# Projections of two graph layers as three rounded products in place of fp32 ones

## The diff under test

For the first 15 runs of layers 3 and 4, ScalarE writes both halves of the sum rounded (`outT_hi`), VectorE subtracts that from PSUM to give the low part (`outT_lo`), and the projection is three rounded products per half. The weights are split once a layer by VectorE (`split_w`), at pair 5 of runs 0 and 8. The last run's projection stays in fp32, and its sum is copied as before.

```diff
@@ project
+                pe.wait_ge(w_ready, 2 + r // CHUNKS)
...
+                    if r == RUNS - 1:
+                        for half in range(DH):
+                            last = pe.matmul(last_banks[t][:, 0:D], outT[:, half, at], w3[:, half, :],
+                                             start=half == 0, stop=half == DH - 1)
+                        last.then_inc(last_projected, 1)
+                        continue
+                    rows = rows_bank[t // 2][:, t % 2 * D:(t % 2 + 1) * D]
                     for half in range(DH):
-                        rows = last_banks[t][:, 0:D] if r == RUNS - 1 else rows_bank[t // 2][:, t % 2 * D:(t % 2 + 1) * D]
-                        last = pe.matmul(rows, outT[:, half, t * P:(t + 1) * P], w[:, half, :],
-                                         start=half == 0, stop=half == DH - 1)
+                        pe.matmul(rows, outT_hi[:, half, at], w_hi[:, half, :], start=half == 0, stop=False)
+                        pe.matmul(rows, outT_hi[:, half, at], w_lo[:, half, :], start=False, stop=False)
+                        last = pe.matmul(rows, outT_lo[:, half, at], w_hi[:, half, :], start=False, stop=half == DH - 1)
@@ ScalarE
+            def keep_out_hi(r):
+                act.wait_ge(multiplied3, PAIRS * (r + 1))
+                act.wait_ge(projected if r else out_back, r if r else CHUNKS)
+                for half in range(DH):
+                    act.activation(in_row_order(outT_hi[:, half, :]), by_squares(out_bank3[r % 2][half]), ACT.Copy)\
+                       .then_inc(outT_hi_ready, 1)
...
                     if pair == 1:
-                        keep_out(act, copy, 0, CHUNKS + r - 1)
+                        if r:
+                            keep_out_hi(r - 1)
+                        else:
+                            keep_out(act, copy, 0, CHUNKS - 1)
@@ VectorE
+            def keep_out_lo(r):
+                for half in range(DH):
+                    dve.wait_ge(outT_hi_ready, DH * r + half + 1)
+                    dve.tensor_tensor(in_row_order(outT_lo[:, half, :]), by_squares(out_bank3[r % 2][half]),
+                                      in_row_order(outT_hi[:, half, :].bitcast(F32)), ALU.subtract)\
+                       .then_inc(outT_ready[half], 1)
+
+            def split_w(k):
+                if k == 0:
+                    dve.wait_ge(w_ready, 1)
+                else:
+                    dve.wait_ge(late_loaded, 16 * LATE_LOADS)
+                    dve.wait_ge(projected, CHUNKS)
+                w = w3 if k else w2
+                dve.tensor_copy(w_hi, w[:]).then_inc(w_hi_ready, 1)
+                dve.wait_ge(w_hi_ready, k + 1)
+                dve.tensor_tensor(w_lo, w[:], w_hi.bitcast(F32), ALU.subtract).then_inc(w_ready, 1)
...
                     if pair == 1:
-                        keep_out(dve, dve.tensor_copy, 1, CHUNKS + r - 1)
+                        if r:
+                            keep_out_lo(r - 1)
+                        else:
+                            keep_out(dve, dve.tensor_copy, 1, CHUNKS - 1)
...
+                    if r in (0, CHUNKS) and pair == 5:
+                        split_w(r // CHUNKS)
```

More of the change, by code:

```diff
@@ L1048, in graph_layers @@
         row_part = sp.sb("row_part", [P, NT, QUARTERS])
-        early = sp.sb("early", [P, 5892])
+        with ExitStack() as plain:
+            early = Space(nc, plain, "gl").sb("early", [P, 5122])
+        early_r = sp.sb("early_r", [P, 5122], F32R)
+        late_r = sp.sb("late_r", [P, 4 * D], F32R)
         def view(tensor, at, *dims):
@@ L1067, in graph_layers @@
         outT = view(early, 2048, DH, CN)
+        outT_hi = view(early_r, 2048, DH, CN)
+        outT_lo = view(early_r, 1024, DH, CN)
         y = view(early, 3072, CT, D)
@@ L1083, in graph_layers @@
         w_in = view(early, 4610, DH, D)
+        w_hi, w_lo = view(late_r, 0, DH, D), view(late_r, DH * D, DH, D)
         w2 = sp.sb("w2", [P, DH, D])
@@ L1136, in graph_layers @@
         late_turned, late_stored = sp.sem("late_turned"), [sp.sem(f"late_stored{k}") for k in range(2)]
+        outT_hi_ready, w_hi_ready = sp.sem("outT_hi_ready"), sp.sem("w_hi_ready")
         outT_ready = [sp.sem(f"outT_ready{i}") for i in range(DH)]
@@ L1526, in project @@
                     pe.wait_ge(outT_ready[half], C + 1)
-                if r == CHUNKS:
-                    pe.wait_ge(late_loaded, 16 * LATE_LOADS)
+                pe.wait_ge(w_ready, 2 + r // CHUNKS)
                 pe.wait_ge(y_ready, C)
-                w = w2 if r < CHUNKS else w3
                 for t in range(CT):
-                    for half in range(DH):
-                        rows = last_banks[t][:, 0:D] if r == RUNS - 1 else rows_bank[t // 2][:, t % 2 * D:(t % 2 + 1) * D]
-                        last = pe.matmul(rows, outT[:, half, t * P:(t + 1) * P], w[:, half, :],
-                                         start=half == 0, stop=half == DH - 1)
-                    if r == RUNS - 1:
-                        last.then_inc(last_projected, 1)
+                    at = slice(t * P, (t + 1) * P)
+                    if r == RUNS - 1:
[5 more added lines that the diff above has]
+                    rows = rows_bank[t // 2][:, t % 2 * D:(t % 2 + 1) * D]
+                    for half in range(DH):
+                        pe.matmul(rows, outT_hi[:, half, at], w_hi[:, half, :], start=half == 0, stop=False)
+                        pe.matmul(rows, outT_hi[:, half, at], w_lo[:, half, :], start=False, stop=False)
+                        last = pe.matmul(rows, outT_lo[:, half, at], w_hi[:, half, :], start=False, stop=half == DH - 1)
                 if r < RUNS - 1:
@@ L1601, in keep_out, with in_row_order, by_squares @@
                      bank.rearrange("p (g t i) -> p g t i", t=CT, g=SQUARES)).then_inc(outT_ready[half], 1)
+        def in_row_order(to):
+            return to.rearrange("p (t g i) -> p g t i", t=CT, g=SQUARES)
+        def by_squares(bank):
+            return bank.rearrange("p (g t i) -> p g t i", t=CT, g=SQUARES)
         def scalar_program(act):
```

## What the kernel has to compute

```python
def _L2_gnn_ref(x, adj, W, b):
    rowsum = adj.sum(axis=1)
    d = jnp.power(rowsum, -0.5)
    d = jnp.where(jnp.isinf(d), 0.0, d)
    adj_norm = d[:, None] * adj * d[None, :]
    return (adj_norm @ x) @ W.T + b

def _L3_gnn_ref(H, A_tilde, W):
    d = jnp.sum(A_tilde, axis=1) ** (-0.5)
    A_norm = d[:, None] * A_tilde * d[None, :]
    return jax.nn.relu(A_norm @ H @ W)
```

## The kernel as it stood

| | |
|---|---|
| median of 3 runs | 3010.39 us (3010.27 to 3011.62) |
| profiled execution: time, span | 3009.67 us, 3007.9 us |
| busy over the span: PE, DVE, ACT, POOL | 98%, 70%, 63%, 25% |
| 2400 to 2450 us (a stretch of layers 3 and 4): PE, DVE, ACT busy | 50.00, 27.08, 18.07 us |
| the same stretch: granted clock, DMA share | 1.00, 0.88 |
| line 1534 (the projection): records, first and last start | 256, 2289.6 to 2997.0 us |

### Profiler output for the unedited kernel

One profiled execution on the slowest core, in us unless ns is written; L12 is line 12 of the kernel. 1 busy time (PEld: TensorE's weight loads), 2 busy tenths in 40 slices (PEclk: granted clock), 3 DMA queues, 4 the chain that ended last, 5 costly groups with the idle time before them and its releaser, 6 DMA issues.

```text
span 3007.9 us, 45374 instructions
## 1 busy us (share of the span) xinstructions
PE 2946.6 (98%) x16612; PEld 2182.2 (73%) x16612; DVE 2101.2 (70%) x3607; ACT 1885.6 (63%) x2705; POOL 750.4 (25%) x454
## 2 busy tenths in 40 slices
PE   8999999999999999999998999999999999999998
PEld 5777777777777777777775555555558888788886
DVE  6777777777777777777757977888535645655454
ACT  4677777777777777777774777777653333433332
POOL 2123331233312333123302455445500101000000
PEclk9999999999999999999999999999999999999999
DMA  6555566555664556645535354444279898999882
GB/s 187 153 156 179 180 197 179 150 179 178 202 179 149 179 178 200 176 151 179 172 111 212 129 176 155 154 154 157 70 183 224 202 206 203 219 210 217 197 202 57
DMA packets 387181, 521.84 MB, mean 173 GB/s; under 512 B 38672, under 2 KB 316432, under 8 KB 370576
## 3 DMA queue, kind: packets, MB, share of 16 engines
q1 hardware_dynamic: 361920, 432.41, 52.1%
q10 hardware_dynamic: 18144, 66.07, 7.0%
q0 software_dynamic: 6896, 20.45, 2.3%
HBM read 430.71 MB, written 88.08 MB: 172 GB/s over the span
## 4 chain that ended last, share of the span: by engine, by line
PE 87%; DVE 4%; DMA 3%; issue 3%; ACT 2%; POOL 1%; SPq 1%; POOLq 0%; DVEq 0%; ACTq 0%
PE at_o L615 14%; PE gl_four L1508 12%; PE at_turn L589 10%; PE at_turn L602 9%; PE gl_quad L1561 7%; PE gl_quad L1562 7%; PE gl_quad L1563 7%; PE at_score L589 5%; PE at_score L602 5%; PE gl_quad L1491 3%; PE at_mixed L624 2%; PE gl_four L1534 2%; DMA adjT<-at_probs 1%; DMA gl_first_weights<-in_adj 1%; DVE at_probs L875 1%
## 5 line engine op out<-in xcount | busy, mean ns | idle before, releaser
L726 ACT ACTIVATE at_probs<-at_probs,at_minus_max 128x1024 f32<-128x1024 f32 x512 | 581.6, 1139 | 10.2 <-DVE at_minus_max L880 9.4
L875 DVE CUSTOM_DVE_ANT_0 at_probs<-at_turn,at_bias 128x1024 f32<-128x1024 f32 x336 | 407.9, 1214 | 185.9 <-PE at_turn L589 183.1
L512 POOL TENSOR_SCALAR at_masked<-at_bias 128x512 bf16<-128x512 f32 x180 | 365.0, 2048 | 498.3 <-DMA at_bias<-in_adj 405.5
L735 ACT ACTIVATE at_pT<-at_turn 128x1024 f32<-128x1024 f32 x342 | 345.8, 1023 | 220.6 <-PE at_turn L602 220.6
L615 PE MATMUL at_o<-at_pT,at_values 128*64 128x256 f32 x4096 | 470.3, 382 | 0.0
L1508 PE MATMUL gl_four<-gl_early,gl_first_wh 128*128 128x512 f32 x1024 | 462.4, 594 | 4.3 <-ACT gl_early L1635 4.3
L1660 ACT ACTIVATE gl_split<-gl_units 128x1024 fp32r<-128x1024 f32 x256 | 263.8, 1056 | 278.6 <-PE gl_quad L1563 278.6
L615 PEld LDWEIGHTS at_o<-at_pT,at_values 128*64 128x64 f32 x4096 | 282.4, 137 | 172.9 <-issue 43.2
L1561 PE MATMUL gl_quad<-gl_split,gl_rows_hi 128*128 128x512 f32 x1024 | 402.3, 393 | 4.7 <-DVE gl_split L1858 4.7
L1562 PE MATMUL gl_quad<-gl_split,gl_rows_hi 128*128 128x512 f32 x1024 | 398.5, 389 | 0.0
L1563 PE MATMUL gl_quad<-gl_split,gl_rows_lo 128*128 128x512 f32 x1024 | 398.5, 389 | 0.0
(11 more groups left out here) (136 smaller groups left out, 3861.9 us busy)
## 6 DMA issues: line engine op xcount, KB each, us to landing
gl_units<-adjT SPq DMA_DIRECT2D x512, 256.0 KB, 7.8
at_bias<-in_adj SPq DMA_DIRECT2D x128, 512.0 KB, 6.0
gl_first_weights<-in_adj SPq DMA_DIRECT2D x32, 2048.0 KB, 9.5
at_values<-v_heads ACTq DMA_DIRECT2D x126, 512.0 KB, 4.1
at_probs<-in_adj SPq DMA_DIRECT2D x208, 256.0 KB, 3.4
adjT<-at_probs SPq DMA_DIRECT2D x832, 64.0 KB, 2.7
gl_early<-x SPq DMA_DIRECT2D x160, 128.0 KB, 2.7
adjT<-gl_early SPq DMA_DIRECT2D x192, 64.0 KB, 1.8
```

Source lines behind the costliest of these rows:

```text
L512: pool.tensor_scalar(masked[:, g % MASKS, :], part, 0.0, MASKED / SCALE, ALU.is_equal, ALU.mult)\
L726: act.activation(part, part, ACT.Exp, bias=minus_max[:, k, t:t + 1], scale=1.0, accum_out=sums[:, k, t, pp:pp + 1]).then_inc(prob_ready, 1)
L735: act.activation(pT[:, j % PT_SLOTS, :], place[:], ACT.Copy).then_inc(pT_ready, 1)
L875: dve.tensor_tensor_reduce(out=ring[:, place_in_ring(u, pp), t, :], in0=place[:], in1=bias[:, t, at], scale=SCALE, scalar=LOWEST, op0=ALU. ...
```

## Timing with the edit

Run time stayed within half a per cent, down by 0.25%.

The changed kernel takes 3002.01 us (median of 8 runs, 3000.55 to 3005.79) against 3010.33 us (8 runs, 3006.74 to 3013.91): a ratio of 0.9975, with an interval from 0.9964 to 0.9986. It is faster by 8.3 us between the medians, or 0.25% by the ratio, whose interval reaches from 0.14% to 0.36%. The profiled executions show 3001.85 us with a span of 3000.1 us, against 3009.67 and 3007.9 us.

A forecast was written before the change was run, and what follows sets the result against it. Layers 3 and 4 were taken as bound by TensorE: 0.35 to 0.55 us saved per projection, 5 to 8 us over fifteen, 1 us allowed for weight splits, summed as about 6.5 us less: 3004 us, range 2997 to 3018.

The forecast's parts named there:

- The length before: TensorE, layers 3 and 4: a projection of 16 fp32 records was taken to last 3.45 us, 0.215 us a record.
- The open term: TensorE's projection: weight load of each of 24 rounded products, hidden less well; 0.12 to 0.13 us a product, 2.9 to 3.1 us.
- the floor by columns: TensorE's new projection by columns alone: 24 products of 256 columns at 0.113 us, 2.7 us.
- The way to the slower side: TensorE's projection: loads can't overlap, 0.19 us a product, 4.5 us a projection; kernel said to gain 16 us, to 3026 us.
- The additions off the path: VectorE: low part of the sums, about a microsecond a chunk, needed only two pairs later, so costing no time.
- The allowance of 1 us: VectorE: two splits of the weights come where it runs late after adding rows; 1 us allowed as loss.
- the waits of 4.7 us: TensorE waiting for VectorE's split tiles, in four places before the change; taken as sign that VectorE runs late after adding rows.

## Looking back

### Why the prediction was right

The forecast was 3004 us, some 6.5 us less, from a shorter projection on TensorE's path. The measured 3002.0 us against 3010.3 us is 8.3 us less, for that reason.

**The main cause** is TensorE's own time. In these two layers it waits only 5.5 us in all (before the change), and it goes through the changed projection 15 times. As 16 records of 256 columns (8 fp32 products of two records each) a projection took 3.45 us, as 24 rounded products it takes 2.80 us; the starts of neighbouring projections moved from 46.99 to 46.35 us apart. With all additions on ScalarE and VectorE left in and TensorE alone put back to fp32, the kernel took 3010.06 us and the distance was 46.99 us again.

**The length before** was read as 3.45 us, 0.215 us a record, and held. The arithmetic behind it: per column a record of this fp32 product costs twice a rounded product (0.84 against 0.44 ns) and there are two, so fp32 costs about four column passes where the split form has three. The saving is 19% of the projection and not a quarter: an fp32 product took 0.108 us per pass of 256 columns (0.431 / 4), a rounded one 0.117 us. The Trainium skill, page "FP8 and Floating Point Precision", section "TensorE Precision Notes", says that true fp32 takes four passes through the array; the trace agrees in the main, with 0.431 us for a product of 256 columns, 3.8 times the 0.113 us that 256 columns take at the pace of the wide rounded products.

**The open term**, the weight load of each product, was put between the floor by columns and 0.13 us from eight transposes that started 0.109 us apart although each load is shown with a longer duration. The forecast of 0.12 to 0.13 us a product was slightly too high: 0.117 us. The reading of the transposes was right: with the products cut to 128 and to 192 columns the pace stayed at 0.112 us, which is the load's floor, and 256 columns lie just above it. By the Trainium skill, page "TensorE: Matmul & The Clock Gate", section "LDWEIGHTS (loading the stationary operand)", a load takes its columns divided by 1.2 in ns, so an estimate of 107 ns for 128; the measured 112 ns is near that. The way to the slower side, a load of 0.19 us that overlaps no other, didn't occur: the shown duration is not the pace.

**The additions off the path** held. Two copies of 0.60 us on ScalarE and two subtractions of 0.69 us on VectorE a chunk (1.4 us where about one was forecast), instead of one copy on each of the two engines, and the splits of the weights, left the time at 3010.06 us when they stood alone.

**The allowance of 1 us** was wrong in place, reason and size. It was put on VectorE's splits of the weights, at a place where VectorE runs late after adding rows, and the waits of 4.7 us before the change were read as a sign of that. Only one of those four waits lies there, and it was 1.21 us before and 1.20 us after, over by 2630.29 us when the second split had just begun. The other three lie at the end of the layer ahead. The loss is there, 2.2 us in the profiled execution, one chunk of 512 rows earlier. In that chunk ScalarE waits up to 4.9 us for the row tiles of the next layer while the DMA engines are full (share 1.04), the split tiles come late, and TensorE waits. It waits 0.5 us more (3.9 against 3.5 us in this chunk), and the clock then fell to its lower level: eight products took 3.44 us in place of about 1.9. Together that is 2.0 of the 2.2 us. That it waits longer because it arrives earlier is argued and not shown; two more kernels with a short projection, of 128 and 192 columns, waited 4.7 and 5.4 us there and had a fall of the clock too. With these loads left out of both kernels, the chunk took 46.99 and 46.35 us like the ordinary ones, and the kernels stood 9.1 us apart (2995.84 and 3004.91 us), near the full 15 x 0.65 = 9.7 us.

So the sum is 9.7 us gained, 2.2 us given back at the change of layers, and 0.3 us gained by small shifts elsewhere (the first projection already started 0.4 us earlier): 7.8 us between the profiled spans (3007.9 and 3000.1 us), where the medians give 8.3 us. Two errors of the forecast, a pace a little too slow and a loss too small, cancelled in part. Its sum was also off: 5 to 8 us less the 1 us allowed gives about 5.5 us and not 6.5, and the range up to 3018 us didn't reach the 3026 us of its own slower case. That the number came so near is in part luck.

### What to carry to other kernels

Where TensorE is hardly ever idle, count what it does in column passes and check the count against the weight loads: three rounded products beat one fp32 product of 256 columns by 0.65 us a projection, as the load of each (0.112 us) still fits under its columns (0.113 us at the pace of the wide products). With fewer columns the gain shrinks fast. At 192 it is gone: 24 products took 2.66 us, against an estimate of 16 x 192 x 0.84 ns = 2.6 us for fp32. At 128 the split would lose (an estimate: 24 x 0.112 = 2.7 us against 16 x 0.112 = 1.8 us, as each of the 16 fp32 records has a load too). A saving repeated in every chunk can be given back in a chunk that waits for memory, so look for such a chunk before multiplying.

### What the runs showed that was not expected

- The weight load's floor is as low as 0.112 us for 128 columns, though each load of the projection is shown with 0.19 us.
- TensorE's clock fell to 1.2 GHz (granted clock 0.51) after a wait of 2.25 us in the changed kernel, and eight products later it was back. In the kernel with 128 columns a wait of 2.88 us was followed by no fall (1.00), while an earlier one of 1.80 us was (0.50). The length of the last wait alone doesn't tell it.
- Leaving out 3.7 MB of loads that the profile books as a wait of a few microseconds saved 5.9 us in the kernel before the change (3010.79 to 3004.91 us), over two thirds of what the whole change of the projections saved.
